# Decoder layer, self-attention: one step for the mean squares, one for the cosine product, two for the mix

### What is the reference?

```python
q = (h @ w_qc @ w_qup).reshape(b, t, H, D).transpose(0, 2, 1, 3)   # H = 8 heads, D = 64
q = _rmsnorm(_apply_partial_rope(q, cos, sin), g_qnorm)
k = _rmsnorm(_apply_partial_rope(h @ w_k, cos, sin), g_knorm)
...
g = jax.nn.sigmoid(q @ w_gate + b_gate)
g = g / jnp.clip(g.sum(-1, keepdims=True), 1e-06)
mixed = g[..., 0:1] * comp_out + g[..., 1:2] * sel_out + g[..., 2:3] * sw_out
x = mixed.transpose(0, 2, 1, 3).reshape(b, t, GROUPS, H // GROUPS * D)
y = jnp.einsum('btgf,gfi->btgi', x, w_out_group).reshape(b, t, GROUPS * INTER)
return y @ w_out
```

### What does the change do?

The sum of squares, its scaling and the power are each one step over nine heads (eight of the queries and the key) in place of one over eight and one over one. The cosine product is one step over both halves of the tokens. The four mix products become two, each over the two banks X and Y (`k.ps[:, 6:8, :]`). The loops on TensorE are not touched.

```diff
-        if what in ("ms_q", "ms_k"):
-            ready, done, heads = ((self.q_read, self.msq_ready, slice(0, H)),
-                                  (self.qs_done, self.msk_ready, slice(H, H + 1)))[what == "ms_k"]
-            ms_st = self.ms_steps
-            if what == "ms_q":
-                ms_st.start(n)
-            ms = self.ms[:, :, heads]
-            dve.wait_ge(ready.sem, ready.value(n, ready.per))
-            ms_st.done(dve.tensor_reduce(ms, self.sq[:, :, heads, :], AX.X, ALU.add))
-            dve.tensor_scalar(ms, ms, 1 / D, WS * WS * 1e-6, ALU.mult, ALU.add).then_inc(done.sem, 1)
+        if what == "ms":
+            st = self.ms_steps
+            st.start(n)
+            dve.wait_ge(self.q_read.sem, self.q_read.value(n, 2))
+            dve.wait_ge(self.qs_done.sem, self.qs_done.value(n, 1))
+            st.done(dve.tensor_reduce(self.ms[:, :, :], self.sq[:, :, :, :], AX.X, ALU.add))
+            dve.tensor_scalar(self.ms[:, :, :], self.ms[:, :, :], 1 / D, WS * WS * 1e-6, ALU.mult, ALU.add)\
+                .then_inc(self.ms_ready.sem, 1)
...
             st.start(n)
-            for s in range(2):
-                cos = bc(k.rope_sb[:, s, 0:32], 1, H + 1)
-                last = dve.tensor_tensor(self.rope1[:, s, :, :], self.qraw[:, s, :, 0:32], cos, ALU.mult)
-            st.done(last)
+            st.done(dve.tensor_tensor(self.rope1[:, :, :, :], self.qraw[:, :, :, 0:32],
+                                      bc(k.rope_sb[:, :, 0:32], 2, H + 1), ALU.mult))
...
-    def pool_norms(self, pool, n, ready, heads):
-        pool.wait_ge(ready.sem, ready.value(n, 1))
-        half = self.k.minus_half[:, 0:2 * (heads.stop - heads.start)].rearrange("p (s h) -> p s h", s=2)
-        pool.tensor_tensor(self.rq[:, :, heads], self.ms[:, :, heads], half, ALU.pow).then_inc(self.rq_ready.sem, 1)
+    def pool_norms(self, pool, n):
+        pool.wait_ge(self.ms_ready.sem, self.ms_ready.value(n, 1))
+        half = self.k.minus_half[:, 0:2 * (self.H + 1)].rearrange("p (s h) -> p s h", s=2)
+        pool.tensor_tensor(self.rq[:, :, :], self.ms[:, :, :], half, ALU.pow).then_inc(self.rq_ready.sem, 1)
...
         if j == 3:
-            for p in range(4):
-                dve.wait_ge(self.cb_ps.sem, self.cb_ps.value(b1, p + 1))
-                dve.tensor_tensor(self.mixm[:, p, :], self.OT[:, par, p, :], (self.X, self.Y)[p % 2], ALU.mult)\
-                    .then_inc(self.cb_used.sem, 1)
+            for p in (0, 2):
+                dve.wait_ge(self.cb_ps.sem, self.cb_ps.value(b1, p + 2))
+                dve.tensor_tensor(self.mixm[:, p:p + 2, :], self.OT[:, par, p:p + 2, :], k.ps[:, 6:8, :], ALU.mult)\
+                    .then_inc(self.cb_used.sem, 2)
             dve.wait_ge(self.cb_used.sem, self.cb_used.value(b1, 4))
             dve.tensor_tensor(self.mixT, self.mixT, self.mixm[:, :, 256:512], ALU.add)\
                 .then_inc(self.mix_ready.sem, 1)
```

More of the change, by code:

```diff
@@ L1234, in __init__ @@
         self.kvhi_ready = S("kvhi_ready", 1)
-        self.msq_ready = S("msq_ready", 1)
-        self.msk_ready = S("msk_ready", 1)
-        self.rq_ready = S("rq_ready", 2)
+        self.ms_ready = S("ms_ready", 1)
+        self.rq_ready = S("rq_ready", 1)
         self.rope_ready = S("rope_ready", 1)
@@ L1285, in __init__ @@
         self.dx_step = S("dx_steps", 1)
-        self.ms_step = S("ms_steps", 2)
+        self.ms_step = S("ms_steps", 1)
         self.kc_step = S("kc_steps", 3)
@@ L1367, in dve_front @@
             st.start(n)
-            dve.wait_ge(self.rq_ready.sem, self.rq_ready.value(n, 2))
+            dve.wait_ge(self.rq_ready.sem, self.rq_ready.value(n, 1))
             rq = self.rq[:, :, :].rearrange("p s h -> p (s h)")
@@ L1612, in pool_keys_low @@
                            ALU.subtract).then_inc(self.KSlo_ready.sem, 1)
[L1614 to L1618, removed]
     def pe_scores(self, pe, b, par, p):
@@ L1953, in vector @@
         self.k.self_vector_small(dve)
-        for what in ("ms_q", "ms_k"):
-            self.dve_early(dve, st, 0, what)
+        self.dve_early(dve, st, 0, "ms")
         self.dve_early(dve, st, 1, "stats")
@@ L1970, in vector @@
         self.dve_shifted(dve, 0, 0)
-        for what in ("ms_q", "ms_k"):
-            self.dve_early(dve, st, 1, what)
+        self.dve_early(dve, st, 1, "ms")
         self.dve_front(dve, rope, 1, 1, "rope")
@@ L2014, in vector @@
                     if ahead:
-                        self.dve_early(dve, st, b + 2, "ms_q")
-                        self.dve_early(dve, st, b + 2, "ms_k")
+                        self.dve_early(dve, st, b + 2, "ms")
                         self.dve_front(dve, rope, b + 2, par, "rope")
@@ L2077, in gpsimd @@
         self.pool_rope(pool, 0)
-        self.pool_query_norms(pool, 0)
-        self.pool_key_norms(pool, 0)
+        self.pool_norms(pool, 0)
         self.pool_rstd(pool, 1)
@@ L2085, in gpsimd @@
         self.pool_rope(pool, 1)
-        self.pool_query_norms(pool, 1)
-        self.pool_key_norms(pool, 1)
+        self.pool_norms(pool, 1)
         pool.wait_ge(self.k.cleared, 2)
@@ L2095, in gpsimd @@
             self.pool_rope(pool, b + 2)
-            self.pool_query_norms(pool, b + 2)
-            self.pool_key_norms(pool, b + 2)
+            self.pool_norms(pool, b + 2)
         self.k.cross_masks(pool)
```

### What did one profiled run look like?

One profiled execution on the slowest core, in us unless ns is written; L12 is line 12 of the kernel. 1 busy time (PEld: TensorE's weight loads), 2 busy tenths in 40 slices (PEclk: granted clock), 3 DMA queues, 4 the chain that ended last, 5 costly groups with the idle time before them and its releaser, 6 DMA issues.

```text
span 1168.9 us, 33739 instructions
## 1 busy us (share of the span) xinstructions
PE 981.7 (84%) x13530; PEld 729.4 (62%) x13530; DVE 821.3 (70%) x2710; ACT 580.3 (50%) x1301; POOL 406.0 (35%) x530
## 2 busy tenths in 40 slices
PE   3799999999999999975888888888888883499991
PEld 1567777777777777753555555655555552399991
DVE  6699999999999999753567677777677762244444
ACT  1355555555555555431456556655556561255550
POOL 7533333333333322103112244343425325355562
PEclk9999999999999999995899899999899996699996
DMA  5000000000000009998000000000000000222216
GB/s 128 1 4 9 2 11 2 11 3 11 2 11 2 11 2 206 177 177 134 1 2 2 7 16 18 4 20 2 20 2 20 13 9 19 57 76 77 81 56 216
DMA packets 61240, 47.46 MB, mean 41 GB/s; under 512 B 6317, under 2 KB 55376, under 8 KB 60576
## 3 DMA queue, kind: packets, MB, share of 16 engines
q1 hardware_dynamic: 56496, 36.71, 15.9%
q0 software_dynamic: 4592, 8.60, 2.2%
HBM read 17.57 MB, written 28.64 MB: 40 GB/s over the span
## 4 chain that ended last, share of the span: by engine, by line
PE 53%; DVE 30%; ACT 6%; issue 5%; POOL 3%; DMA 2%; SPq 1%; POOLq 0%; DVEq 0%; ACTq 0%
PE ps L378 6%; PE ps L754 4%; PE ps L1708 3%; DVE x_mneg L765 3%; PE ps L837 3%; PE ps L804 3%; PE ps L666 3%; PE ps L1689 2%; PE ps L748 2%; DVE x_mneg L764 2%; DVE a_mixm L1770 2%; ACT x_E L826 2%; PE ps L1453 2%; PE ps L1720 2%; DVE a_mneg L1645 2%
## 5 line engine op out<-in xcount | busy, mean ns | idle before, releaser
L826 ACT ACTIVATE x_E<-ps 128x512 f32<-128x512 f32 x256 | 152.5, 612 | 97.0 <-PE ps L804 97.0
L764 DVE TENSOR_REDUCE x_mneg<-ps 128x2 f32<-128x384 f32 x128 | 71.3, 557 | 89.4 <-PE ps L748 89.0
L754 PE MATMUL ps<-x_QM,x_KT 32*128 32x256 f16 (+2 forms) x768 | 101.3, 238 | 30.2 <-ACT x_E L826 20.0
L1697 ACT ACTIVATE a_E<-ps 128x512 f32<-128x512 f32 x128 | 77.8, 608 | 56.0 <-PE ps L1689 56.0
L765 DVE TENSOR_REDUCE x_mneg<-ps 128x2 f32<-128x640 f32 x128 | 104.1, 814 | 0.0
L478 POOL DMA_INDIRECT expert_rows<-f_ost,f_idu x78 | 76.8, 984 | 66.1 <-DVE f_ost L447 53.0
L1599 POOL TENSOR_TENSOR a_rope<-a_qraw,rope_sb 128x144 f32<-128x144 f32 x32 | 15.7, 491 | 237.3 <-ACT a_sq L1545 237.3
L754 PEld LDWEIGHTS ps<-x_QM,x_KT 32*128 32x128 f16 x768 | 53.2, 93 | 67.5 <-ACT x_E L826 26.3
L1727 ACT COPY a_OT<-ps 128x448 f32<-128x448 f32 x65 | 34.6, 532 | 116.9 <-PE ps L1708 116.9
L1112 POOL TENSOR_TENSOR x_rstd<-x_ve,minus_half 128x2 f32<-128x2 f32 x16 | 11.5, 720 | 213.4 <-DVE x_ve L622 213.4
L1689 PE MATMUL ps<-a_QT,a_KT 128*128 128x64 f16 (+2 forms) x1280 | 79.6, 210 | 0.0
(11 more groups left out here) (361 smaller groups left out, 2738.7 us busy)
## 6 DMA issues: line engine op xcount, KB each, us to landing
sorted_rows<-pad_row SPq DMA_DIRECT2D x8, 2080.0 KB, 32.8
f_xs<-sorted_rows SPq DMA_DIRECT2D x39, 130.0 KB, 2.2
f_y<-expert_rows SPq DMA_DIRECT2D x4, 1024.0 KB, 7.0
ffn_raw<-in_L_ffn_W_dram SPq DMA_DIRECT2D x8, 256.0 KB, 2.7
out_dram<-f_y SPq DMA_DIRECT2D x8, 256.0 KB, 5.2
expert_rows<-f_ost,f_idu POOLq DMA_INDIRECT x78
sorted_rows<-r_rows,r_posu POOLq DMA_INDIRECT x64, 2.4
ctx_all<-in_ctx_dram SPq DMA_DIRECT2D x1, 512.0 KB, 6.5
```

The lines of the kernel that those rows point to most:

```text
L754: pe.matmul(out, weights, moving, start=start, stop=False, skip_group_check=True)
L764: dve.tensor_reduce(m[:, :, 0], S[:, :, 0:192], AX.X, ALU.max, negate=True)
L826: act.activation(self.E32[:, u % 2, h % 4, :], self.t_bank(h), ACT.Exp).then_inc(self.exp_done.sem, 1)
L1697: act.activation(self.E32[:, h, :], self.t_bank(h), ACT.Exp).then_inc(self.exp_done.sem, 1)
```

### What were the times without the change?

| | before |
|---|---|
| median of 3 executions | 1169.58 us (1169.28 to 1175.8) |
| profiled execution, its time and its span | 1170.67 us, 1168.9 us |
| mean granted TensorE clock | 0.948 |
| busy: TensorE, VectorE, ScalarE, GpSimd | 981.7, 821.3, 580.3, 406.0 us |
| chain that ended last, by engine | TensorE 53%, VectorE 30%, ScalarE 6% |
| mix products (L1770) on that chain | 2% of the span |

### What was expected?

The prediction took self-attention's path, alternating between VectorE and TensorE, as the bound: front -3.5 us and mix +12.5 us sum to +9 us, forecast 1178 us, range 1171.5 to 1184.

### What happened to the run time?

The edit cost 1.4% of the run time.

The change made the kernel slower: 1185.02 us median of 4 executions (1183.75 to 1188.32) against 1172.69 us of before on the same occasion (1169.28 to 1176.62), a ratio of 1.0135 with a 95% interval of 1.0106 to 1.0165. That is 12 to 19 us; the two medians by themselves give 1.0105, 12.3 us, at the edge of it. The forecast was 1178 us with a range up to 1184.

A forecast was written before the change was run, and what follows sets the result against it.

The forecast's parts named there:

- Both places of the change lie on the path to the end.: Self-attention: path runs on VectorE from last head's sums into the next batch, then TensorE alone; front and mix both on it.
- The front saves 0.25 us a batch, 14 times, -3.5 us.: Front on VectorE: merged reduce saves about 0.14 us, merged cosine product 0.08 to 0.15 us; -3.5 us over 14 batches.
- The mix costs 0.75 us a batch, +12.5 us.: Mix: VectorE idles while TensorE fills both banks; 3.75 us from first spread product against 3.0, 16 times and at the end.
- The powers end before the scaled queries are due.: Front: GpSimd's powers end before VectorE's scaled queries are due, early or late, so they add no time.
- The delay might be absorbed in the second half of the batch.: Strongest contrary case: TensorE's order absorbs the mix delay where it alone is busy, only the front counts; 1166 us, no chance stated.

### Why was the prediction wrong?

The main cause of the slowdown is that VectorE and TensorE no longer work on the two mix banks at the same time. With one step over both banks, the first multiply waits until TensorE has filled both (0.70 us after the first spread product instead of 0.42), and TensorE gets neither back until the step has ended, then VectorE stands still while both are filled again. From the first spread product to the value projection it is 3.97 us instead of 3.06, and the batch went from 29.44/29.60 us to 30.37/30.52. (A batch is the time from one mix to the next; it has two lengths in turn.) With the two-bank mix alone, and the mean squares, power and cosine product as before, the batch was 30.36/30.52 us and the kernel 1.08% slower (0.57 to 1.58%). With four products as before but handed over in pairs it was 30.35/30.51 us: the hand-over costs, not the two-bank operand. With four products that each waited for their own bank alone, and only the release in pairs, it was 29.92/30.08 us: the late release makes 0.48 us of the loss and the two late starts the other 0.44.

Point by point:

- *Both places of the change lie on the path to the end.* True of the kernel before. What was missing is how far the next path lies behind. For the front (mean squares, power, cosine product) it did not lie behind at all: TensorE's work of the last head ended when VectorE's did.
- *The front saves 0.25 us a batch, 14 times, -3.5 us.* This step failed: the batch did not shorten at all. With the front merged and the four mix products as before it was 29.44/29.60 us as before, and the kernel 0.9983 of before (0.9958 to 1.0007). VectorE waited for the block means, which TensorE finishes after 16 matmuls of the output projection, the keys of the head and the transposes. The trace of before had it in sight: TensorE's block means ran from 318.96 to 319.37 us, and the product of VectorE that needs them began at 319.43 us, so there was no room. With 8 of those 16 matmuls left out, both in before and with the front merged, the merged front did save time: 0.38 us in one batch and 0.12 in the next. The forecast's size was off as well. The durations of the merged reduce (1.34 us) and cosine product (0.75 us) were right, but the second scaling step, which goes too, was not counted, and VectorE's stretch shortened by 0.38 us (3.42 to 3.04), not by 0.25. That the mean of 0.38 and 0.12 is again 0.25 is chance.
- *The mix costs 0.75 us a batch, +12.5 us.* The mechanism was right, VectorE standing still while TensorE fills both banks, and the size too small: 0.91 us in the mixes read, 0.92 by the period. The spread of a pair of banks was counted at 0.62 to 0.63 us until VectorE starts, but the two-bank step starts 0.70 us after it the first time, and 0.72 us the second (0.77 with the 0.05 us until TensorE is released). Also the new path was priced from the 1.22 us of the step alone, without the 0.05 us hand-over at its end. The sum itself had two slips: its terms (0.42 + 0.2, 1.22, 0.63, 1.22) make 3.69 us and not 3.75, and 17 times 0.75 is 12.75 and not 12.5. Measured, 0.70 + 1.23 + 0.05 + 0.72 + 1.23 + 0.04 make the 3.97 us.
- *The powers end before the scaled queries are due.* It held for the change in the running pipeline, where the power ended at 297.87 us in the batch read and the scaled queries began at 298.04; only two waits of 2.0 us in all are left, at the start. But that rested on the lost saving: with the front merged and half the output projection left out, the queries waited for the power 9 times, 7 of them in every other batch of the running pipeline, and that is why only 0.12 us came out there. So this step would have held the saving to 0.12 us in every other batch even without TensorE's wait.
- *The delay might be absorbed in the second half of the batch.* It was not. The period rose by the whole 0.92 us.
- The sum was +9 us, and self-attention lengthened by 14.4 us between the first and the last mix. The difference is 5.4 us. The two misses make 6.2: 3.5 us of savings that did not come and 16 times 0.17 us, 2.7 us, of the mix. Of the 0.8 us left over, 0.5 is that the forecast's 12.5 us stand for more than the 16 intervals between the first and the last mix (12.0); the other 0.3 lie in the last three intervals, which lengthened by 1.4 us and not by 2.8, and in the two short batches of before. The measured ratio, 1.0135 (1.0106 to 1.0165), is in line with 14 us.

The Trainium skill bears on the mix in two places. *Perfetto Trace Analysis*, section "Matmuls", says that independent groups of matmuls should rotate through different PSUM banks so that the evacuation of one overlaps the next group's matmuls. This case's traces agree: handing back one bank at a time took 3.06 us and two banks at a time 3.97.

The Trainium skill, *Perfetto Trace Analysis*, section "Optimizing Scalar/DVE Operations", says that grouping into larger operations can improve throughput if the engine is saturated, and that where it is not but causes bubbles on other engines, breaking instructions up may let work complete sooner. The traces agree with the second: TensorE waited for VectorE's mix in 15 batches, and the merge brought 6.6 us less of busy time on VectorE and 14 us more of self-attention. The busy share alone does not tell the two cases apart here. VectorE was 70% busy over the whole execution before, but 89% from 100 to 500 us, inside self-attention, where TensorE was 96% busy.

### What carries over to other kernels?

Before two steps are merged, look at what each of them waits for and what each of them frees: where the parts hand buffers back and forth with another engine, the merged step turns an overlap into taking turns, and that costs far more (0.92 us a batch here) than the time that merging two multiplies saves (0.07 us a pair). And before a saving on the chain of waits is counted, look at the other engine's last piece of work ahead of the same join; the chain names only the one that ended last, even where the other ended within 0.1 us of it. Then ask what comes next: here GpSimd's power ended only 0.17 us before the scaled queries began, and would have held back a part of the saving. Read the change of a pipelined kernel from its period: here it repeats to 0.02 us in all but two batches, while whole executions of one kernel scatter by several us.

### What was not expected of the hardware?

A multiply of 1024 elements per partition over two banks takes 1.22 us and two of 512 take 1.29 to 1.30 us back to back, though each of the two shows 0.68 us in the lines: they overlap in part. The one step started 0.07 us later after TensorE than the first of two (0.70 against 0.63 us, the first pair of a mix), and so the merge itself gained nothing.

GpSimd's power over 128x18 elements took 3.68 us in one step. Before, the two took 2.93 us (128x16) and 0.70 us (128x2), 3.63 us in all: joining them saved nothing there.
